# Taking the input by groups of segments, and starting the first head's products with the first group

### Which function is being tuned?

```python
def _layernorm(x, axis=-1, eps=1e-05):
    m = jnp.mean(x, axis=axis, keepdims=True)
    v = jnp.var(x, axis=axis, keepdims=True)
    return (x - m) / jnp.sqrt(v + eps)
...
        H, DK, DV = (16, 128, 128)
        SEG = 64
...
        q = (x @ Wq).reshape(Bsz, seq, H, DK).transpose(0, 2, 1, 3)
        k = (x @ Wk).reshape(Bsz, seq, H, DK).transpose(0, 2, 1, 3)
        v = (x @ Wv).reshape(Bsz, seq, H, DV).transpose(0, 2, 1, 3)
...
        beta = jax.nn.sigmoid(betas)

        def step(carry, seg):
            mem, z = carry
            qq, kk, vv = seg
            sigma_q = jax.nn.elu(qq) + 1.0
            scores = jnp.einsum('bhsk,bhtk->bhst', qq, kk) / scale
            if CAUSAL:
                scores = jnp.where(causal_mask, scores, -jnp.inf)
            att_dot = jax.nn.softmax(scores, axis=-1) @ vv
            att_mem = sigma_q @ mem / (sigma_q @ z)
            sigma_k = jax.nn.elu(kk) + 1.0
...
                delta = vv - sigma_k @ mem / (sigma_k @ z)
                mem_new = mem + jnp.einsum('bhsk,bhsv->bhkv', sigma_k, delta)
            z_new = z + sigma_k.sum(axis=-2, keepdims=True).transpose(0, 1, 3, 2)
            att = beta * att_mem + (1.0 - beta) * att_dot
...
    x = x + _layernorm(_L0_attn_ref(_layernorm(x, axis=-1), L0_attn_Wq, L0_attn_Wk, L0_attn_Wv, L0_attn_Wo, L0_attn_betas), axis=-1)
```

### What was edited?

The input is loaded by groups: one transfer brings 128 tokens of each of the four batches. Statistics stay on VectorE, which now also computes a shift (minus the mean times the inverse deviation); ScalarE scales and shifts the input in place. TensorE's turns and ScalarE's copies of a group become products of body -1 with banks of their own ("xt"), and body -1 gets its own order on every engine, beginning with group 0. `bodies` calls `first_body` for it and `body` for the rest. The bodies from 0 on keep their order. `input_turned` makes the products of body -1 wait for the copies of their own group.

```diff
+FIRST = [("xt", 0), ("xt", 1), ("k", 0), ("xt", 2), ("xt", 3), ("q", 0), ("V", 0), ("sc", 0), ("q", 1), ("xt", 4),
+         ("V", 1), ("xt", 5), ("k", 1), ("q", 2), ("xt", 6), ("PT", 0), ("k", 2), ("xt", 7), ("sc", 1), ("V", 2),
+         ("sc", 2), ("sk", 0), ("k", 3), ("sk", 1), ("V", 3), ("q", 3), ("PT", 1), ("sk", 2), ("sk", 3), ("sc", 3),
+         ("PT", 2)]
+FIRST_BANKS = [3, 0, 1, 2, 0, 2, 0, 1]
...
 def plan_banks():
-    used, turn, bank = [0] * 4, {}, {}
+    bank = dict(zip(PRODUCTS, BANKS))
+    bank.update({("xt", i): k for i, k in enumerate(FIRST_BANKS)})
+    used, turn = [0] * 4, {}
     for n in range(-1, H + 1):
-        for at, name in enumerate(PRODUCTS):
-            if in_body(n, name):
-                bank[name] = BANKS[at]
-                turn[n, name] = used[BANKS[at]]
-                used[BANKS[at]] += 1
+        for name in FIRST if n < 0 else PRODUCTS:
+            if n < 0 or in_body(n, name):
+                turn[n, name] = used[bank[name]]
+                used[bank[name]] += 1
     return bank, turn
...
-            for b in range(B):
-                sp.dma_start(xin[:, b], x_v[b]).then_inc(loaded_x[b], 16)
-                if b == 1:
+            for j in range(NJ):
+                sp.dma_start(xin[:, j], x_v[j]).then_inc(loaded_x[j], 16)
+                if j == 1:
                     load_w(0, 0)
...
-            for b in range(B):
-
-                pool.wait_ge(x_var, b + 1)
-                pool.tensor_tensor(rstd[:, b * NJ:(b + 1) * NJ], vareps[:, b * NJ:(b + 1) * NJ], minushalf[:],
+
+            def x_rstds(g):
+                pool.wait_ge(x_var, g + 1)
+                pool.tensor_tensor(rstd[:, g * NJ:(g + 1) * NJ], vareps[:, g * NJ:(g + 1) * NJ], minushalf[:],
                                    ALU.pow).then_inc(x_rstd, 1)
 
...
+            def first_body(n):
+                x_rstds(0)
+                x_rstds(1)
+                plus_one(n, "k", 0)
+                x_rstds(2)
+                x_rstds(3)
+                plus_one(n, "q", 0)
+                plus_one(n, "k", 1)
+                plus_one(n, "q", 1)
+                plus_one(n, "k", 2)
+                plus_one(n, "k", 3)
+                plus_one(n, "q", 2)
+                plus_one(n, "q", 3)
 
...
-            def apply_norm(b):
-                dve.wait_ge(x_rstd, b + 1)
-                for j in range(NJ):
-                    t = b * NJ + j
-                    dve.tensor_scalar(xnorm[:, b, j], xin[:, b, j], mv[:, t, 0:1], rstd[:, t:t + 1],
-                                      ALU.subtract, ALU.mult).then_inc(x_normed, 1)
-
-            for b in range(B):
-                dve.wait_ge(loaded_x[b], 16)
-                for j in range(NJ):
-                    dve.bn_stats(stats[:, b * NJ + j], xin[:, b, j]).then_inc(x_stats, 1)
-                for j in range(NJ):
-                    t = b * NJ + j
-                    dve.wait_ge(x_stats, NJ * 2 * b + j + 1)
-                    dve.bn_aggr(mv[:, t], stats[:, t]).then_inc(x_stats, 1)
-                dve.wait_ge(x_stats, NJ * 2 * (b + 1))
-                dve.tensor_scalar(vareps[:, b * NJ:(b + 1) * NJ], mv[:, b * NJ:(b + 1) * NJ, 1], EPS, None,
+            def x_sums(g):
+
+                dve.wait_ge(loaded_x[g], 16)
+                for b in range(B):
+                    dve.bn_stats(stats[:, g * B + b], xin[:, g, b]).then_inc(x_seen, 1)
+
+            def x_variance(g):
+                for t in range(g * B, (g + 1) * B):
+                    dve.wait_ge(x_seen, t + 1)
+                    dve.bn_aggr(mv[:, t], stats[:, t]).then_inc(x_aggr, 1)
+                dve.wait_ge(x_aggr, B * (g + 1))
+                dve.tensor_scalar(vareps[:, g * B:(g + 1) * B], mv[:, g * B:(g + 1) * B, 1], EPS, None,
                                   ALU.add).then_inc(x_var, 1)
-                if b:
-                    apply_norm(b - 1)
-            apply_norm(B - 1)
-            dve.wait_ge(consts, 10)
-
-
-            dve.wait_ge(beta_e, 1)
-            dve.tensor_scalar(bB, b1, 0.5, 0.5, ALU.mult, ALU.add).then_inc(beta_e, 1)
-            dve.wait_ge(beta_e, 2)
+
+            def x_shift(g):
+
+                at = slice(g * B, (g + 1) * B)
+                dve.wait_ge(x_rstd, g + 1)
+                dve.scalar_tensor_tensor(out=xshift[:, at], in0=mv[:, at, 0], scalar=-1.0, in1=rstd[:, at],
+                                         op0=ALU.mult, op1=ALU.mult).then_inc(x_shifts, 1)
+
+            def betas():
+
+                dve.wait_ge(beta_e, 1)
+                dve.tensor_scalar(bB, b1, 0.5, 0.5, ALU.mult, ALU.add).then_inc(beta_e, 1)
 
...
+            def first_body(n):
+                x_sums(0)
+                x_variance(0)
+                x_sums(1)
+                x_shift(0)
+                x_variance(1)
+                x_sums(2)
+                x_sums(3)
+                x_shift(1)
+                x_variance(2)
+                x_variance(3)
+                betas()
+                x_shift(2)
+                scores_shift(n, 0)
+                x_shift(3)
+                values(n, 0)
+                sigmas(n, "k", 0)
+                values(n, 1)
+                row_sums(n, 0)
+                sigmas(n, "q", 0)
+                sigmas(n, "q", 1)
+                scores_shift(n, 1)
+                sigmas(n, "k", 1)
+                values(n, 2)
+                sigmas(n, "k", 2)
+                row_sums(n, 1)
+                scores_shift(n, 2)
+                values(n, 3)
+                sigmas(n, "k", 3)
+                row_sums(n, 2)
+                sigmas(n, "q", 2)
+                scores_shift(n, 3)
+                sigmas(n, "q", 3)
 
...
-            for b in range(B):
-                for c in range(DC):
-                    g = b * DC + c
-                    act.wait_ge(xT_written[g % 4], g // 4 + 1)
-
-                    act.copy(xT[:, c].rearrange("p g (i t r s) -> p (g i) t r s", i=2, t=2, r=2)[:, :, b // 2 ^ b % 2, b // 2],
-                             work[g % 4][:].rearrange("p (i s) -> p i s", s=SEG)).then_inc(xT_copied, 1)
-            act.wait_ge(loaded_beta, 16)
-            act.activation(b1, braw, ACT.Tanh, scale=0.5).then_inc(beta_e, 1)
             act.wait_ge(consts, 10)
+
+            def norm_x(g):
+                act.wait_ge(x_shifts, g + 1)
+                for b in range(B):
+                    t = g * B + b
+                    ins = act.activation(xin[:, g, b], xin[:, g, b], ACT.Identity, bias=xshift[:, t:t + 1], scale=rstd[:, t:t + 1])
+                ins.then_inc(x_normed, 1)
+
+            def x_turned_out(n, i):
+                g, c = i // DC, i % DC
+                k = n.BANK["xt", i]
+                act.wait_ge(filled[k], n.turn(("xt", i)) + 1)
+
+                act.copy(xT[:, c, g].rearrange("p (i h s) -> p i h s", i=2, h=B),
+                         work[k][:].rearrange("p (h i s) -> p i h s", i=2, h=B)).then_inc(freed[k], 1)
+
+            def beta_tanh():
+                act.wait_ge(loaded_beta, 16)
+                act.activation(b1, braw, ACT.Tanh, scale=0.5).then_inc(beta_e, 1)
 
...
+            def first_body(n):
+                norm_x(0)
+                x_turned_out(n, 0)
+                x_turned_out(n, 1)
+                norm_x(1)
+                beta_tanh()
+                x_turned_out(n, 2)
+                raw_copy(n, "k", 0)
+                x_turned_out(n, 3)
+                raw_copy(n, "q", 0)
+                exps(n, "k", 0)
+                exps(n, "q", 0)
+                norm_x(2)
+                raw_copy(n, "q", 1)
+                exps(n, "q", 1)
+                x_turned_out(n, 4)
+                norm_x(3)
+                x_turned_out(n, 5)
+                probs(n, 0)
+                raw_copy(n, "k", 1)
+                exps(n, "k", 1)
+                raw_copy(n, "q", 2)
+                exps(n, "q", 2)
+                probs_turned(n, 0)
+                x_turned_out(n, 6)
+                raw_copy(n, "k", 2)
+                exps(n, "k", 2)
+                x_turned_out(n, 7)
+                keys_turned(n, 0)
+                probs(n, 1)
+                keys_turned(n, 1)
+                raw_copy(n, "k", 3)
+                probs(n, 2)
+                exps(n, "k", 3)
+                probs_turned(n, 1)
+                raw_copy(n, "q", 3)
+                keys_turned(n, 2)
+                keys_turned(n, 3)
+                exps(n, "q", 3)
+                probs_turned(n, 2)
 
...
-            for b in range(B):
-                pe.wait_ge(x_normed, NJ * (b + 1))
-                for c in range(DC):
-                    g = b * DC + c
-                    if g >= 4:
-                        pe.wait_ge(xT_copied, g - 3)
-                    for j in range(NJ):
-                        ins = pe.transpose(work[g % 4][:, j * P:(j + 1) * P], xnorm[:, b, j, c * P:(c + 1) * P], ident[:])
-                    ins.then_inc(xT_written[g % 4], 1)
-            pe.wait_ge(xT_copied, DC * B)
 
...
+            def turn_x(n, i):
```

(73 more changed lines are left out.)

### What does the profiler show before the change?

The page is one execution under the profiler, slowest core; times in us unless marked ns, Lnnn a source line. Parts: engine busy times, 40 slices in busy tenths (PEclk is TensorE's granted clock), DMA queues, the critical chain, the costliest instruction groups (busy, mean ns, idle before and its releaser), DMA issues.

```text
span 1236.8 us, 21522 instructions
## 1 busy us (share of the span) xinstructions
PE 1155.9 (93%) x7828; PEld 852.5 (69%) x7828; DVE 739.0 (60%) x2090; ACT 585.9 (47%) x1415; POOL 224.1 (18%) x246
## 2 busy tenths in 40 slices
PE   5889999999999999999999999886989999997984
PEld 4566877877868778778787787775656666564543
DVE  5576766766767667667676676639411111395787
ACT  3356556556575565565755655642223333231010
POOL 4112122121121221211212212003140001261111
PEclk9899999999999999999999999977799999998997
DMA  8000000000000000000000000105821111121012
GB/s 293 13 2 14 14 1 14 1 14 14 2 14 14 1 14 1 14 14 1 15 14 2 14 1 1 56 14 184 327 81 43 43 47 39 43 83 54 1 34 69
DMA packets 44231, 50.17 MB, mean 41 GB/s; under 512 B 3448, under 2 KB 39936, under 8 KB 44000
## 3 DMA queue, kind: packets, MB, share of 16 engines
q1 hardware_dynamic: 41488, 41.57, 10.2%
q0 software_dynamic: 2640, 7.21, 1.7%
HBM read 36.45 MB, written 12.32 MB: 39 GB/s over the span
## 4 chain that ended last, share of the span: by engine, by line
PE 86%; DVE 8%; issue 2%; POOL 1%; DMA 1%; ACT 1%; SPq 0%; POOLq 0%; DVEq 0%; ACTq 0%
PE work L1326 18%; PE work L1341 10%; PE work L1580 10%; PE work L1417 9%; PE readp L1432 8%; PE memp L1454 6%; PE memp L1599 5%; PE work L1367 3%; PE work L1393 3%; PE work L1405 3%; PE work L1353 2%; PE memp L1714 1%; PE work L1377 1%; PE memp L1591 1%; DVE arena L744 1%
## 5 line engine op out<-in xcount | busy, mean ns | idle before, releaser
L478 POOL TENSOR_TENSOR arena<-arena,ones_s 128x512 f32<-128x512 f32 x128 | 133.1, 1040 | 644.7 <-ACT arena L1053 394.2
L1326 PE MATMUL work<-arena,wqkv 128*128 128x512 f32 x512 | 238.7, 600 | 0.7 <-ACT arena L1027 0.7
L1074 ACT ACTIVATE arena<-readp,rden 64x128 f32<-64x128 f32 x448 | 162.1, 362 | 62.6 <-DVE rden L621 56.5
L1326 PEld LDWEIGHTS work<-arena,wqkv 128*128 128x128 f32 x512 | 90.1, 191 | 82.2 <-issue 77.4
L1580 PE MATMUL work<-arena 128*128 (+1 forms) x312 | 142.1, 599 | 0.0
L627 DVE SCALAR_TENSOR_TENSOR delta<-readp,rden,arena 64x128 f32<-64x128 f32 x384 | 134.4, 350 | 9.6
L1432 PEld LDWEIGHTS readp<-mem,arena 128*128 128x128 f32 x896 | 114.9, 195 | 26.4 <-issue 24.7
L1341 PE MATMUL work<-wqkv,arena 128*128 128x128 f32 x1024 | 129.7, 281 | 1.2 <-ACT arena L1060 1.2
L1053 ACT COPY arena<-work 128x512 f32<-128x512 f32 x128 | 74.9, 585 | 112.5 <-PE work L1326 111.9
L1085 ACT COPY mem<-memp 128x258 f32<-128x258 f32 x224 | 73.2, 380 | 113.2 <-PE memp L1454 101.1
L1432 PE MATMUL readp<-mem,arena 128*128 128x129 f32 x896 | 123.1, 281 | 2.7 <-issue 2.3
(11 more groups left out here) (166 smaller groups left out, 1530.0 us busy)
## 6 DMA issues: line engine op xcount, KB each, us to landing
arena<-in_L_ffn_w_gate_up_dram SPq DMA_DIRECT2D x8, 1024.0 KB, 13.9
arena<-in_L_ffn_w_down_dram SPq DMA_DIRECT2D x8, 512.0 KB, 12.3
arena<-rows_by_expert SPq DMA_DIRECT2D x23, 128.0 KB, 2.0
outputs_by_expert<-arena POOLq DMA_DIRECT2D x23, 128.0 KB, 2.0
arena<-in_L_attn_x_dram SPq DMA_DIRECT2D x4, 512.0 KB, 5.1
wqkv<-in_L_attn_Wq_dram SPq DMA_DIRECT2D x16, 128.0 KB, 2.2
wqkv<-in_L_attn_Wk_dram SPq DMA_DIRECT2D x16, 128.0 KB, 2.4
wqkv<-in_L_attn_Wv_dram SPq DMA_DIRECT2D x16, 128.0 KB, 2.5
```

Source lines behind the costliest of these rows:

```text
L478: pool.tensor_tensor(plus1[:, qk], raw[:, qk, g], ones_s[:].to_broadcast([P, S]), ALU.add).then_inc(plus1_done[c], 1)
L1074: ins = act.activation(fromm[own(r + p), g % 2, jj + r], readp[r][o, p, 0:DK], ACT.Copy, scale=rden[o, i % 2, b:b + 1])
L1326: ins = pe.matmul(w[:], wqkv[:, m, qk, x], xT[:, x, g], start=(x == 0), stop=(x == DC - 1))
```

### How fast was the old version?

| | before |
|---|---|
| time, median of 3 runs | 1238.32 us (1238.13 to 1240.07) |
| time of the profiled execution | 1238.52 us |
| its span in the trace | 1236.8 us |
| mean granted clock of TensorE | 0.963 |
| TensorE (PE) busy | 1155.9 us, 93% |
| VectorE (DVE) busy | 739.0 us, 60% |
| ScalarE (ACT) busy | 585.9 us, 47% |
| GpSimd (POOL) busy | 224.1 us, 18% |

### What happened to the run time?

The edit saved 0.70% of the run time.

| | before | after |
|---|---|---|
| time, median of 8 runs each | 1240.32 us (1238.13 to 1242.78) | 1230.88 us (1229.87 to 1235.3) |
| time of the profiled execution | 1238.52 us | 1229.87 us |
| its span in the trace | 1236.8 us | 1228.1 us |
| first product of head 0 | 20.06 us | 14.55 us |
| start of head 0's recurrence | 55.95 us | 46.59 us |

The ratio of after to before is 0.9930, with a 95% interval from 0.9915 to 0.9944: the kernel became 9.4 us faster by the medians. In the traces the recurrence begins 9.36 us earlier, and what follows it lasts as long as before (1228.1 - 46.59 = 1181.5 us, against 1236.8 - 55.95 = 1180.9 us).

A forecast was written before the change was run, and what follows sets the result against it. Bound first by the chain to TensorE's first product, then TensorE: first product 12.5 us, 29 us of products, 6 us of turns, 1 us of waits put the recurrence near 49 us, 7 us earlier: 1231.3 us (1227.5 to 1236.0).

The forecast's parts named there:

- The path: From 90 us TensorE is busy 40.00 of 40.00 us, so an earlier recurrence start reaches the end almost whole.
- 7 us off 1238.32 us: Head 0's recurrence begins near 49 us instead of 55.95 us, 7 us earlier, giving 1231.3 us.
- That the holes close: Before head 0's recurrence, the new order fills TensorE's waits of 3.6 and 1.2 us.
- the clock: Between 40 and 50 us TensorE's granted clock was 0.67, costing about 2.5 us by the doubled times.
- The first product at 12.5 us: Group 0's statistics, aggregation, power, shift, scalings, two turns and two copies bring TensorE's first product to about 12.5 us.
- the 1.6 us allowed: On the way to the first product, four scalings on ScalarE take 1.6 us.
- A first product at full speed: Head 0's products and turns on TensorE were counted at full clock, about 29 us plus 6 us of turns.
- 6 us of moved turns: The other six turns, about 1 us each, now stand between TensorE's products, only moved.
- a lead of 7.5 us: Without the wait for all batches, TensorE's first product begins some 7.5 us earlier than 20.06 us.
- the allowance: Before the recurrence, 1 us for waits from ScalarE's sixteen added scalings and sigmas chained by GpSimd's single addition buffer.
- the products: Head 0's products and turns on TensorE at full clock take about 29 us, besides 6 us of turns.

### Why was the prediction right in its time, and where its steps were wrong?

The forecast was 1231.3 us, in a range from 1227.5 to 1236.0 us, and 1230.88 us was measured. The path was right: an earlier start of head 0's recurrence reaches the end. What follows that start took 1180.9 us before and 1181.5 us after. TensorE's longest wait soon behind it is 2.7 us, for VectorE, in both traces, and from 90 to 130 us it is busy for 40.00 of 40.00 us. Several terms of the sum were wrong, and that the time came so close is partly luck. The forecast took 7 us off 1238.32 us, the median of three runs; over eight runs the kernel before has 1240.32 us, and the gain was 9.4 us.

**The main cause is the new order of body -1, not the earlier first product.** With the new order alone, on the kernel before, the time was 1230.45 us (ratio 0.9934, interval 0.9910 to 0.9958); the whole change has 0.9930 (0.9915 to 0.9944). It brought the recurrence from 55.95 to 47.55 us with the first product still at 20.13 us. The trace of the kernel before accounts for those 8.4 us. TensorE waited 3.59, 1.22, 0.95 and 0.24 us between its products there, of which one wait of 0.35 us is left, so 5.65 us less. Behind the longest of these waits it ran slowly from 40.7 us, at a granted clock of 0.50 from 40 to 45 us, half speed: four groups that took 1.09, 3.62, 1.12 and 2.15 us where 0.60, 2.05, 0.69 and 1.88 us were taken at full speed, 2.8 us more. Together they make 8.45 us.

**That the holes close was foreseen, with the clock.** The prediction named the waits of 3.6 and 1.2 us and about 2.5 us for the clock, 7.3 us of the 8.4 us. That was right, and it was the larger part.

**The first product at 12.5 us was wrong; it came at 14.55 us.** The input landed about 0.5 us later (5.02 against 4.54 us). A table load of ScalarE, 1.28 us, for which the prediction had no term, ran at 0.79 us before; it began only at 8.37 us now, when VectorE's shift had released ScalarE's first scaling. And four scalings took 2.08 instead of the 1.6 us allowed. On the last the Trainium skill, in "ScalarE: Activation LUTs", section "What ACT_TABLE_LOAD costs", has 186 ns plus 0.833 ns an element, 93 ns for each pointer operand, and 93 ns of overlap from one to the next; my estimate by it is 0.49 us for a scaling of 256 elements with scale and bias from memory. The trace agrees nearly, with 2.08 / 4 = 0.52 us.

**A first product at full speed was wrong; it ran at half speed, and the early start was left with almost nothing.** The prediction set 6 us of moved turns against a lead of 7.5 us, so that little of the lead was counted on, but it had no term for a slow first product. The changed kernel's first product begins 5.58 us earlier than that of the kernel before with the new order alone, and from there it needs 4.62 us more to the recurrence. About 1.9 us of this is the first product, which takes 3.75 us where the other kernel takes half of 3.70 us. About 2.9 us are the six turns between the products: in the chain of work that ended last, 1.16 us for the first two and 0.44 us for each of the other four. What is left is 0.96 us at the recurrence, and the times of the two kernels, whose intervals overlap, don't show it. With the old order and the early start the kernel took 1244.53 us, slower than before, with the waits in TensorE back and two falls of its clock; that depends also on where the turns were put.

**The turns and the allowance were mis-sized the other way, and this too is luck.** Six turns were put at 6 us and cost 2.9 us; the products were put at 29 us and took 27.4 us; 1 us was allowed for waits of the other engines, and 0.35 us came. These errors are 5.7 us together (3.1, 1.6 and 1, as the wait is within the 27.4 us). Against them stand the first product that was 2 us late and its 1.9 us of slowness. So the recurrence, whose terms add up to 48.5 us and which was forecast near 49 us, began at 46.59 us.

**The half speed of the first product comes from TensorE's idle time.** With 24 turns of the identity added to the changed kernel ahead of the input's turns the first product took 1.95 us and the recurrence began at 43.99 us, under the same transfers (370 GB/s from 10 to 15 us in both). The record says a granted clock of 1.00 throughout, but by the doubled spacing of its matmuls TensorE ran at the lower of its two levels, 1.2 GHz, until between 18 and 19 us in the changed kernel, and at 2.4 GHz behind. By "TensorE: Matmul & The Clock Gate" in the Trainium skill, section "What's actually happening", the lower level is what an idle engine starts from. The trace agrees: matmuls of 512 columns came 0.86 us apart in the first product, behind eight turns that were TensorE's first work after 11.89 us without any, and 0.43 us apart in the next.

Still open: which part of the new order closes the holes. The order was changed on all four engines together, and no run changed one of them alone. For the longest hole the trace and the plan of the banks suggest a reason that no run tested. In the old order of body -1 the first turn of the keys comes right behind the scores of group 1 and takes the same bank. VectorE, in its own fixed order, read these scores only at 40.14 us, though TensorE had finished them at 37.12 us:

```profile
40.14 0.42 DVE L641 TENSOR_TENSOR arena<-work,mask 128x256 f32<-128x256 f32 x1
```

In the new order, with the same banks, two other products stand between those scores and that turn.

Left as it was is the wait of 2.7 us for VectorE in head 0's recurrence, in both kernels: the granted clock is 0.83 in the window behind it (80 to 90 us before, 70 to 80 us after), so that it is a hole of the same kind.

### What carries over to other kernels?

When a change lets work begin earlier and reorders it as well, read the span from the first product to the next bound stage: the order shows there, and the lead is worth only what survives what is moved into that span. The longest hole in TensorE's stream cost twice here, 3.6 us as a wait and 2.8 us in the half-speed stretch behind it, so that closing holes was worth more than an earlier start. And the early start ran its first product at half speed (3.75 us) after 11.89 us without work, and at full speed (1.95 us) when TensorE was kept busy ahead.

### What did the runs show of the hardware that was not expected?

The granted clock of the record doesn't show that TensorE ran slowly in the changed kernel up to its first product. From the windows of the changed kernel:

```profile
14.00:18.00 4.00, 3.45 (x4) 1.40 (x5) 0.00 (x0) 4.00 (x6) 0.00 (x0) 1.00 1.09 386
18.00:24.00 6.00, 6.00 (x46) 4.56 (x45) 1.69 (x3) 4.57 (x10) 3.79 (x4) 1.00 1.09 373
```

Both rows say 1.00, but the four matmuls of the first stretch took 3.75 us and the four from 19.29 us took 1.88 us; in the stretch of the kernel before that was slow from 40.7 us the record did say 0.50. At the beginning of this program the spacing of equal matmuls was the safer reading.

A table load of ScalarE came onto the path to the first product. It took 1.28 us in both kernels. In the kernel before it ran at 0.79 us, long ahead of ScalarE's first copy, which waited for TensorE until 10.76 us. In the changed kernel it ran at 8.37 us, right behind the shift that ScalarE's first scaling waits for. What decides between the two was not tested.
